# Output projection, norms and transposes of the last unit by chunks of 128 tokens, its inner layers bank by bank

## What was changed

For the last unit the output projection, LN2A, LN2B and XT2 are done once for each chunk of 128 tokens: chunk 0 in slots 31 to 34, while the items of chunk 1 are still in the pipeline, and chunk 1 in slots 35 to 38. For chunk 0 ScalarE copies the projection out of its bank; for chunk 1 VectorE reads it there, as before for both. The 7 matmuls of keep_warm in slot 36 go, those of slot 37 stay. H1 and H2 of the last unit fill one bank after the other, in place of both banks for each part of the contraction. ScalarE makes the high halves behind H1 for the last unit too, which VectorE did. ScalarE's two gelus of the first H2 bank of unit 2 move from slot 38 to slot 40, and VectorE's two low halves of H1 bank 0 of unit 2 move from slot 36 to slot 37, between the moments and the rest of LN2B.

```diff
...
     return u * ITEMS + off
 
 
+def chunks(u, n):
+
+    return slice(n, n + 1) if u == U - 1 else slice(0, NCU)
+
+
+def parts(u, off):
+
+    return [(0, off - NG), (1, off)] if u == U - 1 else [(0, off)]
+
+
 def fills(slot):
 
     out = []
     for u in reversed(range(U)):
-        steps = [("wo", 0, WO), ("xt2", 0, XT2)]
+        steps = [(kind, n, off) for kind, last in (("wo", WO), ("xt2", XT2)) for n, off in parts(u, last)]
         steps += [("gu", m, GU + m // 2) for m in range(NM)]
         steps += [("h1", n, H1 + n) for n in range(2)] + [("h2", n, H2 + n) for n in range(2)]
         steps += [("w3", 0, W3), ("xt", 0, XT)]
...
 
 
 F_BANKS, A_BANK, X_BANK, OT_BANK = 2, 2, 6, 7
-TAIL_BANKS = {"gu": (2, 3, 4, 5), "h1": (6, 7), "h2": (2, 3), "w3": (4,), "wo": (5,)}
+TAIL_BANKS = {("gu", m): A_BANK + m for m in range(NM)} | {("h1", 0): 6, ("h1", 1): 7, ("h2", 0): 2, ("h2", 1): 3, ("w3", 0): 4, ("wo", 1): 5}
 
 
 def placed():
...
     out, latest, turn = {}, {}, 0
     for s in range(FIRST_SLOT, END_SLOT):
         for u, kind, n in fills(s):
-            if u == U - 1 and kind in TAIL_BANKS:
-                b = TAIL_BANKS[kind][n]
+            if u == U - 1 and (kind, n) in TAIL_BANKS:
+                b = TAIL_BANKS[kind, n]
             else:
                 b, turn = turn, 1 - turn
             out[u, kind, n] = b, latest.get(b)
...
 
         freed_by = {
             "xt": lambda u, n: [(s_xlo, u + 1)],
-            "xt2": lambda u, n: [(s_x2lo, u + 1)],
+            "xt2": lambda u, n: [(s_x2lo, u + n + 1)],
             "qk": lambda u, n: [(s_qs, NG * u + n + 1)],
             "kv": lambda u, n: [(s_kvc, NG * u + n + 1)],
-            "wo": lambda u, n: [(s_yc, u + 1) if u < U - 1 else (s_ln["ln2a"], LN_STEPS["ln2a"] * U)],
+            "wo": lambda u, n: [(s_yc, u + n + 1) if n == 0 else (s_ln["ln2a"], LN_STEPS["ln2a"] * (U + 1))],
             "gu": lambda u, n: [(s_h, NM * u + n + 1)],
             "h1": lambda u, n: [(s_g1, NM * u + 2 * n + 2)],
             "h2": lambda u, n: [(s_g2, NM * u + 2 * n + 2)],
...
                     wait_freed(*before)
                 if kind in ("xt", "xt2"):
                     src, which, t = (xn, "ln1", s_xt) if kind == "xt" else (xn2, "ln2b", s_xt2)
-                    pe.wait_ge(s_ln[which], LN_STEPS[which] * (u + 1))
-                    for c in range(NCU):
+                    pe.wait_ge(s_ln[which], LN_STEPS[which] * (u + n + 1))
+                    for c in range(NCU)[chunks(u, n)] if kind == "xt2" else range(NCU):
                         m = nc.tensor.transpose(f_v[f][:, c, :], src[:, c, :], ident)
                     m.then_inc(t, 1)
                 elif kind == "qk":
...
                 elif kind == "wo":
                     if u == 0:
                         pe.wait_ge(s_last, 16 * 3)
-                    pe.wait_ge(s_oc, ITEMS * (u + 1))
-                    for c in range(NCU):
+                    pe.wait_ge(s_oc, ITEMS * u + NG * (n + 1) if u == U - 1 else ITEMS * (u + 1))
+                    for c in range(NCU)[chunks(u, n)]:
                         for g in range(NG):
                             m = mm(f_v[f][:, c, :], oe[:, u % 2, c, g, 0:P], wo[:, g, :], start=(g == 0), stop=(g == NG - 1))
                     m.then_inc(s_y, 1)
                 elif kind == "gu":
                     if u == 0 and n == 0:
                         pe.wait_ge(s_split, NRAW)
-                    pe.wait_ge(s_x2lo, u + 1)
+                    pe.wait_ge(s_x2lo, u + 1 if u < U - 1 else U + 1)
                     for i, w in enumerate((w1, w2)):
                         m = three(f_2[f][:, i, :], part_of(w, n * P, (n + 1) * P), (xt2[0][:], xt2[1][:]), low_zero=low_zero)
                     m.then_inc(s_gu, 1)
                 elif kind in ("h1", "h2"):
 
-                    if u == U - 1 and n:
-                        return
                     w, src, s, first = (wh1, hid, s_h1, 0) if kind == "h1" else (wh2, gel, s_h2, NM)
-                    banks = [n]
-                    if u == U - 1:
-                        banks.append(n + 1)
-                        if PLACE[u, kind, 1][1]:
-                            wait_freed(*PLACE[u, kind, 1][1])
                     for k in range(NM):
-                        if u == U - 1 or n == 0:
+                        if n == 0:
                             pe.wait_ge(s_hlo, 2 * NM * u + first + k + 1)
-                        for y in banks:
-                            for i in range(2):
-                                a = k * HID + (2 * y + i) * P
-                                m = three(f_2[fill_bank(u, kind, y)][:, i, :], part_of(w, a, a + P), part_of(src, k * TU, (k + 1) * TU),
-                                          start=(k == 0 and i == 0), stop=(k == NM - 1), low_zero=low_zero, skip_group_check=True)
-                            if k == NM - 1:
-                                m.then_inc(s, 1)
+                        for i in range(2):
+                            a = k * HID + (2 * n + i) * P
+                            m = three(f_2[f][:, i, :], part_of(w, a, a + P), part_of(src, k * TU, (k + 1) * TU),
+                                      start=(k == 0 and i == 0), stop=(k == NM - 1), low_zero=low_zero, skip_group_check=True)
+                    m.then_inc(s, 1)
                 elif kind == "w3":
                     for k in range(NM):
                         pe.wait_ge(s_g2, NM * u + k + 1)
...
                         weights(*i2, i0)
                     for f in fills(slot):
                         fill(*f, low_zero)
-                    if slot in [start_of(U - 1, off) for off in (LN2A, LN2B)]:
-                        if slot == start_of(U - 1, LN2A):
-                            pe.wait_ge(s_wt, U * ITEMS)
+                    if slot == start_of(U - 1, LN2B):
+                        pe.wait_ge(s_wt, U * ITEMS)
                         keep_warm(WARM_NORM)
 
             pe.wait_ge(s_set, 1)
...
                         act.wait_ge(s_xlo, u)
                     fn(xt[0][:], ps_f[f][:, 0:TU], ACT.Copy).then_inc(s_xhi, 1)
                 elif kind == "xt2":
-                    act.wait_ge(s_xt2, u + 1)
+                    act.wait_ge(s_xt2, u + n + 1)
                     if u:
                         act.wait_ge(s_gu, NM * u)
-                        act.wait_ge(s_x2lo, u)
-                    fn(xt2[0][:], ps_f[f][:, 0:TU], ACT.Copy).then_inc(s_x2hi, 1)
+                        act.wait_ge(s_x2lo, u + n)
+                    cs = chunks(u, n)
+                    t = slice(cs.start * P, cs.stop * P)
+                    fn(xt2[0][:, t], ps_f[f][:, t], ACT.Copy).then_inc(s_x2hi, 1)
                 elif kind == "qk":
                     act.wait_ge(s_qk, NG * u + n + 1)
                     if u >= 2:
...
                         act.wait_ge(s_split, NPROJ)
                     v = f_2[f].rearrange("p c (k d) -> p c k d", k=2)
                     fn(kkv[:, u % 2, n, :, 1:3, :], v, ACT.Copy).then_inc(s_kvc, 1)
-                elif kind == "wo" and u < U - 1:
+                elif kind == "wo" and n == 0:
                     act.wait_ge(s_y, u + 1)
                     if u == 0:
                         act.wait_ge(s_split, NRAW)
-                    fn(x2[:, u], f_v[f], ACT.Copy).then_inc(s_yc, 1)
+                    fn(x2[:, u, chunks(u, n)], f_v[f][:, chunks(u, n)], ACT.Copy).then_inc(s_yc, 1)
                 elif kind == "gu":
                     i = NM * u + n
                     act.wait_ge(s_gu, i + 1)
...
                         p = 2 * NM * u + NM + k
                         act.wait_ge(s_hlo, p - 3)
                         fn(pre[:, p % 4], f_2[f][:, i, :], ACT.Gelu, scale=sch1[:, k:k + 1]).then_inc(s_g1, 1)
-                    if u < U - 1:
-                        for k in (2 * n, 2 * n + 1):
-                            act.wait_ge(s_g1, NM * u + k + 1)
-                            if u:
-                                act.wait_ge(s_h2, 2 * u)
-                            fn(gel[0][:, k * TU:(k + 1) * TU], pre[:, k % 4], ACT.Copy).then_inc(s_hhi, 1)
+                    for k in (2 * n, 2 * n + 1):
+                        act.wait_ge(s_g1, NM * u + k + 1)
+                        if u:
+                            act.wait_ge(s_h2, 2 * u)
+                        fn(gel[0][:, k * TU:(k + 1) * TU], pre[:, k % 4], ACT.Copy).then_inc(s_hhi, 1)
                 elif kind == "h2":
-                    act.wait_ge(s_h2, 2 * u + n + 1)
-                    if u:
-                        act.wait_ge(s_w3, u)
-                    for i in range(2):
-                        k = 2 * n + i
-                        fn(gel2[:, k], f_2[f][:, i, :], ACT.Gelu, scale=sch2[:, k:k + 1]).then_inc(s_g2, 1)
+                    if (u, n) == (U - 2, 0):
+                        return
+                    for y in range(2) if u == U - 2 else (n,):
+                        act.wait_ge(s_h2, 2 * u + y + 1)
+                        if u:
```

(84 more changed lines are left out.)

## The computation

```python
# x: (16, 512, 128); 16 heads of 32; everything float32
x = x + layernorm(hla(layernorm(x)) @ Wo)      # second-order linear attention, decay 0.99, causal
h = layernorm(x)
h = silu(h @ w1.T * s1) * (h @ w2.T * s2)      # 128 -> 512, ternary weights
h = gelu(h @ h1.T * sh1)                       # 512 -> 512
h = gelu(h @ h2.T * sh2)                       # 512 -> 512
x = x + layernorm(h @ w3.T * s3)               # 512 -> 128
```

## Where the time went without the edit

| | |
|---|---|
| time, median of 3 | 213.61 us (213.27 to 215.46) |
| profiled execution | 213.31 us, span 211.5 us on the slowest core (208.6 to 211.5 over the cores) |
| TensorE matmul busy | 188.5 us (89%) |
| VectorE busy | 140.6 us (66%) |
| ScalarE busy | 90.3 us (43%) |
| GpSimd busy | 60.1 us (28%) |
| granted TensorE clock, mean of the slowest core | 0.985 |

### One profiled run, no edit

How to read it: one execution, slowest core, us unless ns; L and a number is a source line. 1 busy time by engine, 2 the same in 40 slices (tenths; PEclk the granted TensorE clock), 3 DMA queues, 4 the chain that set the end, 5 groups by cost and what they waited for, 6 DMA issues and landing times.

```text
span 211.5 us, 8385 instructions; the slowest of 8 cores (208.6 to 211.5 us)
## 1 busy us (share of the span) xinstructions
PE 188.5 (89%) x3609; PEld 162.0 (77%) x3609; DVE 140.6 (66%) x407; ACT 90.3 (43%) x218; POOL 60.1 (28%) x93
## 2 busy tenths in 40 slices
PE   7395989999999997999999987999999997989960
PEld 2194878887889885788999876889899876778950
DVE  2517497999867997764596475754586794646752
ACT  2232343333343336565544335674233454459420
POOL 1066475878864221101021121211320100200011
PEclk9999699999999999999999999999999999999997
DMA  5999600000000000000000000000000000000001
GB/s 115 190 304 243 182 5 3 3 3 3 5 5 3 3 6 0 5 3 0 3 3 3 3 2 28 3 3 5 3 3 3 3 28 0 3 2 0 5 27 29
DMA packets 5831, 6.55 MB, mean 31 GB/s; under 512 B 544, under 2 KB 3872, under 8 KB 5792
## 3 DMA queue, kind: packets, MB, share of 16 engines
q1 hardware_dynamic: 5792, 5.98, 10.7%
HBM read 5.45 MB, written 0.52 MB: 28 GB/s over the span
## 4 chain that ended last, share of the span: by engine, by line
PE 59%; DVE 18%; issue 8%; DMA 4%; POOL 4%; ACT 4%; SPq 1%; POOLq 0%; DVEq 0%; ACTq 0%
PE ps L325 8%; PE ps L283 7%; PE ps L284 7%; PE ps L312 5%; PE ps L384 5%; PE ps L372 5%; DMA kkv<-w_qk 4%; PE ps L343 4%; PE ps L282 4%; PE ps L430 4%; PE ps L352 3%; DVE pm L748 3%; DVE wt L755 2%; PE ps L463 2%; DVE pds L738 2%
## 5 line engine op out<-in xcount | busy, mean ns | idle before, releaser
L793 POOL TENSOR_TENSOR root<-ve,minus_half 128x2 f32<-128x2 f32 x16 | 11.2, 702 | 67.6 <-DVE ve L649 44.2
L589 ACT ACTIVATE pds<-ps 128x320 f32<-128x320 f32 (+1 forms) x32 | 13.6, 424 | 34.4 <-PE ps L329 25.1
L748 DVE TENSOR_TENSOR pm<-ps,table 128x512 f32<-128x512 f32 x32 | 22.0, 687 | 3.4 <-PE ps L384 2.8
L738 DVE TENSOR_TENSOR pds<-pds,table 128x128 f32<-128x128 f32 x32 | 12.6, 395 | 15.1 <-ACT pds L589 14.9
L325 PE MATMUL ps<-pm,kkv 128*32 128x128 f32 x512 | 20.7, 279 | 2.2 <-DVE pm L748 2.2
L755 DVE TENSOR_TENSOR wt<-ps,table 128x512 f32<-128x512 f32 x32 | 21.7, 679 | 0.0
L814 POOL TENSOR_TENSOR kkv<-kkv,table 128x256 f32<-128x256 f32 x16 | 9.9, 623 | 37.6 <-ACT kkv L533 36.1
L325 PEld LDWEIGHTS ps<-pm,kkv 128*32 128x32 f32 x512 | 12.2, 109 | 8.8 <-issue 7.6
L533 ACT ACTIVATE kkv<-ps 128x512 f32<-128x512 f32 x16 | 9.6, 598 | 16.2 <-PE ps L284 16.2
L283 PE MATMUL ps<-hid_lo,wh_hi 128*128 128x256 f32 x64 | 16.1, 290 | 0.4 <-DVE hid_lo L717 0.4
L372 PE MATMUL ps<-qs,kt 32*128 32x128 f32 x256 | 16.1, 321 | 0.0
(11 more groups left out here) (122 smaller groups left out, 518.9 us busy)
## 6 DMA issues: line engine op xcount, KB each, us to landing
table<-tables SPq DMA_DIRECT2D x1, 580.0 KB, 8.3
kkv<-w_qk SPq DMA_DIRECT2D x2, 256.0 KB, 6.4
kkv<-w_kv SPq DMA_DIRECT2D x2, 256.0 KB, 7.6
gel<-w SPq DMA_DIRECT2D x2, 256.0 KB, 11.1
pre<-h SPq DMA_DIRECT2D x2, 256.0 KB, 10.9
oe<-h SPq DMA_DIRECT2D x2, 256.0 KB, 9.1
x<-h SPq DMA_DIRECT2D x2, 256.0 KB, 7.8
out<-outt SPq DMA_DIRECT2D x4, 128.0 KB, 2.1
```

What stands on the lines that cost most here:

```text
L589: fn(pds[:, n % 8, 0:w], x_v[:, 0:w], ACT.Copy).then_inc(s_pdc, 1)
L738: tt(p_part, p_part, gain[:, c * P:(c + 1) * P], ALU.mult).then_inc(s_pg, 1)
L748: tt(pm[:, n % 2], a_v, lower, ALU.mult).then_inc(s_m, 1)
```

## On the chip

The edit cost 0.58% of the run time.

The changed kernel takes 215.04 us against 213.97 in the same comparison (medians of 20 runs): a ratio of 1.0058, with a 95% interval of 1.004 to 1.0075. It is about 1.2 us slower; 0.5 us faster was forecast, and 215.04 us lies just above the range of 211.2 to 215.0. The ratio leaves out three of the 40 runs (two before, one after), in which some cores showed a lower granted clock and the time was 8 to 10% longer. The forecast started from 213.61 us and the kernel before took 213.97 here, so it is the ratio, and not the level, that says how much the change costs.

A forecast was written before the change was run, and what follows sets the result against it. A chain through VectorE was taken to bound the kernel up to the last output projection, and a nearly full TensorE behind it; about 4.0 us less and 3.5 us more summed to 0.5 us less, 213.1 us, range 211.2 to 215.0.

The forecast's parts named there:

- the sum for the stretch behind the last projection: From the projection's start onward: shorter projection, padding, waits and transposes together take about 4.0 us less.
- half of the projection: Behind the projection's start on TensorE: half of its 2.05 us comes off, 1.0 us less.
- one padding block: Behind the projection on TensorE: the first padding matmuls go, 1.69 us less.
- the wait ahead of the transposes: TensorE's 0.61 us wait goes, with one chunk's norms shorter and two low halves moved into the root wait.
- one transpose: Behind the projection on TensorE: half of the transposes comes off, 0.2 us less.
- the waits ahead of H1 and W3: Unit 2 on TensorE: earlier table load ends a wait of some 0.4 us; W3's wait adds 0.2 us.
- the delay ahead of the projection: Before the last output projection starts: chunk 0's work adds about 3.5 us in all.
- 2.7 us of VectorE work ahead of the last masking: Slots 32 and 33: chunk 0's moments 0.75, normalising 1.2 and moments 0.75 us, hardly any in VectorE's gaps.
- the transpose of chunk 0: On TensorE ahead of the second projection: LN2B's normalising and chunk 0's transpose add another 0.6 us.
- displaced gates: Ahead of the last projection's start: gates displaced by chunk 0's work add 0.2 us.
- The strongest way to the other side: Chunk 0's chain stalls VectorE, last masking slips over 5 us: 215.9 us; slower by over 1% given 0.11.
- the order bank by bank changes little: Last unit's hidden layers: bank order changes little in the sum, as TensorE's own work binds there.

## Looking back

### Why the prediction was wrong

**The main cause of the measured outcome is TensorE's clock.** The kernel is 0.58% slower (1.2 us) since chunk 0's norms open waits on TensorE just before the last projection, and behind them its granted clock falls from 1.00 to 0.50 (of the two levels 2.4 and 1.2 GHz, the lower) from about 179.5 to 186.3 us (worked out from the stretches of 2 us). With TensorE's waits in slots 33 and 34 filled by 12 matmuls on a tile of zeros, and nothing else altered, the clock stays at 1.00 and the ratio to the kernel before is 0.9966 (0.9948 to 0.9984). So the half clock costs 0.92%, 2.0 us. With the waits filled the change is a gain of some 0.7 us, close to the 0.5 us that was forecast.

**The step that failed is the sum for the stretch behind the last projection,** forecast as 4.0 us less. It took over its terms from rows at full clock. From the start of the projection to the scaling behind the last W3 the kernel before took 27.83 us, the changed one 25.65, 2.18 less. With the waits padded it took 23.81, 4.02 less. The terms themselves were nearly right at full clock: half of the projection, one padding block and the wait ahead of the transposes were forecast as 3.3 us and gave 3.06 with the waits padded, and one transpose and the waits ahead of H1 and W3 were forecast as 0.8 and gave 0.96. Missing was the 1.84 us that half clock takes: the projection's 8 matmuls took 1.92 us against 1.06 padded, and the first matmuls of H1 of unit 2 began 0.22 us apart in place of 0.12. Two of the eight cores, whose clock was down for 3.4 us instead of 6.8 behind the same waits, took 24.50 us for this stretch where the others took 25.65 to 26.03.

**What was right: the delay ahead of the projection.** It was forecast as 3.5 us, from 2.7 us of VectorE work ahead of the last masking, 0.6 us for the transpose of chunk 0 that TensorE's order puts before the second projection, and 0.2 us for displaced gates. Measured from a row of the unchanged part the projection starts 3.44 us later (14.98 against 11.54 us): the last masking begins 2.88 us later (12.86 against 9.98), and 0.55 us more lie between its end and the projection (1.43 against 0.88). But the forecast used this delay only as a length. A delay of VectorE by 3 us, while TensorE's work stays the same, is also 3 us in which TensorE stands still, and this was read from no row. The chain: VectorE does the residual of chunk 0 until 176.2, only then the gate products of unit 2; ScalarE, in its fixed order, waits 1.51 us for them and copies the outputs of an earlier item at 177.7; TensorE waits 1.82 us for that copy, then 0.94 us for the last masking, then 0.48 us for chunk 0's normalised values. In 176 to 178 us TensorE was busy 0.20 of 2.00 us, in 178 to 180 it was 1.03. With the chunks undone, their padding block put back and all else kept, the projection stood at 11.55 us, as in the kernel before, and the clock stayed up.

The Trainium skill, on the page "TensorE: Matmul & The Clock Gate" (part 1, "What's actually happening"), says that a gate sets the array's clock by how busy TensorE has been recently, 2.4 GHz when busy and 1.2 when idle. The trace agrees: the granted clock is 0.50 behind the waits, and 1.00 again from 186.3 us, with TensorE nearly always busy since 180.7.

**The strongest way to the other side was named for the wrong reason.** The prediction had slower come from a stall of more than 5 us on GpSimd's root and ScalarE's copy, at 215.9 us. VectorE hardly stalled on either: the root of chunk 0's first norm was ready at 174.6 us and asked for at 175.0. The slower time came with the forecast delay, through the clock.

**That the order bank by bank changes little stays open.** With the chunks undone, and the hidden layers bank by bank, the put-off gelus and the moved halves kept, the kernel took 0.9913 (0.9878 to 0.9948) of the time before. With the chunks, and the hidden layers and their gelus as before, it took 1.0096 (1.0058 to 1.0133). So these parts gain, and the chunks lose, about 1.0% by themselves and 1.45% on top of the others. The trace accounts for 1.35 us of the gain of 1.9. The wait ahead of the transposes is 0.21 in place of 0.61 us. The table for the gates is loaded at 187.28 to 188.56 us, before they are ready at 189.28, where ScalarE in the kernel before was still loading until 190.88, and TensorE's wait of 0.39 us ahead of H1 is gone. So is its wait of 0.19 us for gelus ahead of W3. How much of the gain is the bank order itself, and how much the later gelus or the moved halves, was not separated.

**What the chunks would be worth with the clock up:** with the waits padded they pay 3.32 us ahead of the projection (14.87 against 11.55) and get back 2.67 behind it (23.81 against 26.48). By the traces they lose about 0.6 us even then, by the measured ratios 0.5% (0.9966 against 0.9913, whose intervals just touch at 0.9948). With only the longest wait filled the ratio was 0.9948 (0.9917 to 0.9979), which overlaps the one without chunks, so this loss is likely and not shown.

### What to carry to other kernels

When work is moved forward onto the engine that paces a stretch, ask what the other engines do during the delay, not only how long it is: here 3.4 us of delay on VectorE were waits of 1.8 and 0.9 us on TensorE, and the half clock behind them cost another 2.0 us. A few matmuls on a tile of zeros in the longest wait (7 of them, 1.69 us) won that back; undoing the early chunk gave a ratio of 0.9913 against 0.9948, with intervals that overlap. Terms of a sum that come from matmul rows at full clock may not hold in a kernel where TensorE waits more; look there at the granted clock by short stretches.

### What the runs showed that was not expected

- No single wait of TensorE in the stretch was over 1.82 us, and the clock fell all the same; with that one filled and a wait of 0.94 us left, it did not.
- A low mean clock of a core need not cost time. Both kernels' core 1, busy times from 120 to 150 us, before and then after:
```profile
120.00:150.00 30.00, 27.80 (x624) 24.75 (x622) 17.66 (x47) 14.66 (x35) 5.37 (x13) 1.00 0.03 8
```
```profile
120.00:150.00 30.00, 27.80 (x610) 24.44 (x609) 17.30 (x46) 14.68 (x35) 5.03 (x12) 0.94 0.03 8
```
Core 1 shows 0.94 there in the kernel after and 1.00 before, in code that the change does not touch, and reaches the landmark at 165.34 us in both. So the mean clock of a core (0.952 after and 0.985 before on the slowest ones) says little; where the clock is low says more.
